# Experts: the second product as three float32r products of parts, and b1 added within gelu

**Trace summary.** How to read it: one execution, slowest core, us unless ns; L and a number is a source line. 1 busy time by engine, 2 the same in 40 slices (tenths; PEclk the granted TensorE clock), 3 DMA queues, 4 the chain that set the end, 5 groups by cost and what they waited for, 6 DMA issues and landing times. The chain is left out here.

```text
span 2124.9 us, 39009 instructions
## 1 busy us (share of the span) xinstructions
PE 1848.9 (87%) x12520; PEld 1017.7 (48%) x12520; DVE 1515.6 (71%) x3845; ACT 924.2 (43%) x1694; POOL 685.9 (32%) x852
## 2 busy tenths in 40 slices
PE   4899999999949995999999993799999999679990
PEld 2543333333238884466666672223333332268880
DVE  2678988888446664788888762878889888346665
ACT  1046666666812221444444441066666666512220
POOL 2221333331336663222222111222333331246660
PEclk9679999999969997899999996699999999889995
DMA  8436343331012224011110005436333330023227
GB/s 192 78 53 134 62 76 68 64 62 30 23 63 72 72 72 156 21 41 41 41 41 31 12 12 108 87 66 142 67 62 68 65 61 19 29 90 122 81 69 247
DMA packets 146420, 154.13 MB, mean 73 GB/s; under 512 B 18828, under 2 KB 134540, under 8 KB 145868
## 3 DMA queue, kind: packets, MB, share of 16 engines
q1 hardware_dynamic: 122406, 107.60, 22.8%
q0 software_dynamic: 12928, 34.49, 4.9%
q10 hardware_dynamic: 10886, 9.55, 2.0%
HBM read 86.75 MB, written 58.34 MB: 68 GB/s over the span
## 5 line engine op out<-in xcount | busy, mean ns | idle before, releaser
L615 DVE TENSOR_REDUCE f_M<-bank 128x1 f32<-128x512 f32 x1024 | 672.4, 685 | 186.9 <-PE bank L898 176.8
L525 ACT ACTIVATE f_PT<-bank 128x512 f32<-128x512 f32 x1024 | 565.9, 607 | 264.2 <-PE bank L917 259.5
L898 PE MATMUL bank<-f_KS,f_QS 96*128 96x512 bf16 x1024 | 410.2, 406 | 56.7 <-DVE f_M L615 27.1
L917 PE MATMUL bank<-f_QS,f_KS 99*128 99x512 bf16 x1024 | 382.9, 387 | 28.1 <-ACT f_PT L525 16.8
L917 PEld LDWEIGHTS bank<-f_QS,f_KS 99*128 99x128 bf16 x1024 | 100.0, 100 | 390.4 <-ACT f_PT L525 277.3
L927 PE MATMUL bank<-f_PT,f_V 128*32 128x512 f32 x2048 | 273.0, 603 | 0.0
L898 PEld LDWEIGHTS bank<-f_KS,f_QS 96*128 96x128 bf16 x1024 | 102.0, 100 | 178.6 <-DVE f_M L615 112.5
L1359 POOL TENSOR_TENSOR la_V<-la_VP,gate 128x512 f32<-128x512 f32 x32 | 41.2, 1287 | 309.7 <-ACT la_VP L1393 309.7
L1164 PE MATMUL bank<-f_room,f2m_gT 128*128 x568 | 137.8, 386 | 0.2
L1164 PE MATMUL bank<-f_room,f1m_gT 128*128 x568 | 137.7, 386 | 0.1
L454 POOL DMA_INDIRECT routed_rows<-f_AO,f_rows_i x128 | 123.5, 965 | 42.1 <-issue 42.1
(11 more groups left out here) (255 smaller groups left out, 3062.0 us busy)
## 6 DMA issues: line engine op xcount, KB each, us to landing
f_QS<-q_parts SPq DMA_DIRECT2D x192, 64.0 KB
f_KS<-k_parts SPq DMA_DIRECT2D x168, 64.0 KB
xr<-f_xr SPq DMA_DIRECT2D x16, 512.0 KB, 3.2
f_room<-in_L_ffn_w SPq DMA_DIRECT2D x2, 4096.0 KB, 21.2
fc_rows<-expert_rows SPq DMA_DIRECT2D x16, 512.0 KB, 10.9
la_rows<-expert_rows POOLq DMA_DIRECT2D x14, 512.0 KB, 5.2
q_parts<-f_q SPq DMA_DIRECT2D x16, 384.0 KB, 2.5
k_parts<-f_k SPq DMA_DIRECT2D x16, 384.0 KB, 2.5
```

Of the source, the lines that this page charges most:

```text
L525: act.activation(PT[:, i % 8, :], score_bank(e, i)[:, :], ACT.Exp).then_inc(probs_ready, 1)
L615: dve.tensor_reduce(M[:, t, h:h + 1], SCM[(a * SC + i) % 3][:, :], AX.X, ALU.max).then_inc(scm_drained, 1)
L898: pe.matmul(SCM[(a * SC + i) % 3][:, :], QS[par][0:K_MAX, h, t * P:(t + 1) * P], KS[par][0:K_MAX, h, :], start=True, stop=True).then_inc(s ...
L917: pe.matmul(score_bank(a, i)[:, :], KS[par][0:K_EXP, h, t * P:(t + 1) * P], QS[par][0:K_EXP, h, :], start=True, stop=True).then_inc(sce_fi ...
```

**Timings so far.**

- time, median of 3 runs: 2122.82 us (2121.97 to 2124.51)
- profiled execution: 2126.62 us, span 2124.9 us
- busy, share of the span: PE 87%, PEld 48%, DVE 71%, ACT 43%, POOL 32%
- second product of the experts, first to last start: 620.0 to 819.7 us and 1876.7 to 2076.7 us
- 700 to 750 us, within the experts: PE 50.00, PEld 44.41, DVE 32.26, ACT 10.75, POOL 32.53 us busy; clock 1.00

**Reference program.**

```python
probs = softmax(mla_out @ router_w + router_b)
topw, topi = top_k(probs, 2)                                   # E = 8 experts, two for each token
topw = topw / (topw.sum(-1, keepdims=True) + 1e-08)
h1 = einsum('bsd,edf->ebsf', mla_out, w1) + b1[:, None, None, :]   # D = 256, F = 512
h1 = gelu(h1, approximate=False)
h2 = einsum('ebsf,efd->ebsd', h1, w2) + b2[:, None, None, :]
ffn = hs + 0.3 * einsum('bse,ebsd->bsd', combine, h2)
```

**Patch.** gelu's result G and w2 are each split into a high part, which is a copy written as float32r, and the rest, which is the difference of the two. The second product becomes three products for each of the four pieces: high with high, high with the rest of w2, rest of G with high; all add up in the same PSUM tile. The parts of w2 are made at the beginning of `experts` in 8 chunks, by ScalarE (copy) and VectorE (subtraction, in place of w2). The parts of each tile are made by ScalarE (copy, after gelu) and VectorE (subtraction). gelu now reads PSUM in four instructions of 128 columns, each with its column of b1 as bias, and VectorE's addition of b1 goes. The pipeline gets a fourth stage: the second product of tile s-3 is in slot s. b2's load gets its own semaphore (`b2_loaded`), which is left out below.

```diff
...
@@ -1017,7 +1018,9 @@
     tables, OWN, KEEP, ASIDE = (routing[n] for n in ("tables", "OWN", "KEEP", "ASIDE"))
     LAT, RW = H * KPH, H * KPH + TAIL
     BASE = nth * NT
-    STAGES = 3
+    STAGES = 4
+    CHUNKS = E
+    CW2 = FC * D
     with ExitStack() as ctx:
         def sb(name, shape, dt=F32):
@@ -1028,7 +1031,10 @@
         XN, XT = sb("xn", [P, 2, RW]), sb("xT", [P, 2, P])
         W1 = sb("w1t", [P, 2, F])
-        Hb, GT = sb("hb", [P, 2, FC, P]), sb("gT", [P, 2, FC, P])
+        G = sb("g", [P, 2, FC, P])
+        GHI, GLO = sb("ghi", [P, 3, FC, P], F32R), sb("glo", [P, 3, FC, P], F32R)
+        W2HI = sb("w2hi", [P, E * CW2], F32R)
+        W2LO = w["w2"][:, :].bitcast(F32R)
         Y = sb("y", [P, 2, D])
         offset, dest = sb("offset", [P, NT]), sb("dest", [P, NT], I32)
         zero, pool_carrier = sb("zero", [P, 1]), sb("pool_carrier", [P, NT])
@@ -1036,7 +1042,8 @@
         x_loaded, xT_filled, xT_ready = [sem("x_loaded0"), sem("x_loaded1")], sem("xT_filled"), sem("xT_ready")
         w1_ready = sem("w1_ready")
-        h_filled, h_ready, gT_ready = sem("h_filled"), sem("h_ready"), sem("gT_ready")
+        h_filled, g_ready, ghi_ready, glo_ready = sem("h_filled"), sem("g_ready"), sem("ghi_ready"), sem("glo_ready")
+        w2hi_ready, w2lo_ready = sem("w2hi_ready"), sem("w2lo_ready")
         o_filled, y_ready = sem("o_filled"), sem("y_ready")
         y_stored = [sem("y_stored0"), sem("y_stored1")]
         offset_ready, target_ready, dest_ready, zeroed = (
@@ -1082,8 +1089,8 @@
                     wait(pool, h_filled, BASE + j - 1)
                     pool.tensor_copy(W1[:, buf, :], w["w1"][:, ds(e * F, F)]).then_inc(w1_ready, 1)
-                if tile(s, 2):
-                    j, buf = tile(s, 2)
+                if tile(s, 3):
+                    j, buf = tile(s, 3)
                     pool.wait_ge(y_ready, BASE + j + 1)
                     pool.tensor_tensor(pool_carrier[:, j:j + 1], zero[:, :], zero[:, :], ALU.add)
@@ -1093,13 +1100,25 @@
         @block.scalar
         def _(act):
+            act.wait_ge(w2_loaded, 16 * (nth + 1))
+            for n in range(CHUNKS):
+                part = slice(n * CW2, (n + 1) * CW2)
+                act.activation(W2HI[:, part], w["w2"][:, part], ACT.Copy).then_inc(w2hi_ready, 1)
             for s in SLOTS:
                 if tile(s, 1):
                     j, buf = tile(s, 1)
-                    act.wait_ge(h_ready, BASE + j + 1)
-
-                    wait(act, o_filled, BASE + j - 1)
-                    act.activation(GT[:, buf, :, :], Hb[:, buf, :, :], ACT.Gelu).then_inc(gT_ready, 1)
+                    e = act.value_load(tables[0:1, 0, j:j + 1], min_val=0, max_val=E - 1)
+                    act.wait_ge(h_filled, BASE + j + 1)
+
+                    wait(act, glo_ready, BASE + j - 1)
+                    for f in range(FC):
+                        last = act.activation(G[:, buf, f, :], HB[buf][:, f * P:(f + 1) * P], ACT.Gelu,
+                                              bias=w["b1"][:, ds(e * FC + f, 1)])
+                    last.then_inc(g_ready, 1)
+                    act.wait_ge(g_ready, BASE + j + 1)
+
+                    wait(act, o_filled, BASE + j - 2)
+                    act.activation(GHI[:, j % 3, :, :], G[:, buf, :, :], ACT.Copy).then_inc(ghi_ready, 1)
         @block.vector
         def _(dve):
@@ -1118,19 +1137,21 @@
                     dve.wait_ge(target_ready, BASE + j + 1)
                     dve.scalar_tensor_tensor(dest[:, j:j + 1], target[:, j:j + 1], KEEP[:, j:j + 1], ASIDE[:, j:j + 1],
                                              ALU.mult, ALU.add).then_inc(dest_ready, 1)
-                if tile(s, 1):
-                    j, buf = tile(s, 1)
-                    e = dve.value_load(tables[0:1, 0, j:j + 1], min_val=0, max_val=E - 1)
-                    wait(dve, gT_ready, BASE + j - 1)
-                    dve.wait_ge(h_filled, BASE + j + 1)
-                    dve.tensor_tensor(Hb[:, buf, :, :], HB[buf].rearrange("p (f t) -> p f t", t=P),
-                                      w["b1"][:, ds(e * FC, FC)].unsqueeze(2).to_broadcast([P, FC, P]),
-                                      ALU.add).then_inc(h_ready, 1)
+                if s < 2:
+                    for n in range(s * CHUNKS // 2, (s + 1) * CHUNKS // 2):
+                        part = slice(n * CW2, (n + 1) * CW2)
+                        dve.wait_ge(w2hi_ready, nth * CHUNKS + n + 1)
+                        dve.tensor_tensor(W2LO[:, part], w["w2"][:, part], W2HI[:, part], ALU.subtract).then_inc(w2lo_ready, 1)
                 if tile(s, 2):
                     j, buf = tile(s, 2)
+                    wait(dve, o_filled, BASE + j - 2)
+                    dve.wait_ge(ghi_ready, BASE + j + 1)
+                    dve.tensor_tensor(GLO[:, j % 3, :, :], G[:, buf, :, :], GHI[:, j % 3, :, :], ALU.subtract).then_inc(glo_ready, 1)
+                if tile(s, 3):
+                    j, buf = tile(s, 3)
                     e = dve.value_load(tables[0:1, 0, j:j + 1], min_val=0, max_val=E - 1)
                     if j == 0:
-                        dve.wait_ge(w2_loaded, 32 * (nth + 1))
+                        dve.wait_ge(b2_loaded, 16 * (nth + 1))
                     dve.wait_ge(o_filled, BASE + j + 1)
                     wait(dve, y_stored[buf], stored(j) - 16)
@@ -1147,22 +1168,24 @@
                 if tile(s, 1):
                     j, buf = tile(s, 1)
                     pe.wait_ge(w1_ready, BASE + j + 1)
-                    wait(pe, h_ready, BASE + j - 1)
+                    wait(pe, g_ready, BASE + j - 1)
                     pe.wait_ge(xT_ready, BASE + j + 1)
                     for f in range(FC):
                         last = pe.matmul(HB[buf][:, f * P:(f + 1) * P], W1[:, buf, f * P:(f + 1) * P], XT[:, buf, :],
                                          start=True, stop=True)
                     last.then_inc(h_filled, 1)
-                if tile(s, 2):
-                    j, buf = tile(s, 2)
+                if tile(s, 3):
+                    j, buf = tile(s, 3)
                     e = pe.value_load(tables[0:1, 0, j:j + 1], min_val=0, max_val=E - 1)
                     if j == 0:
-                        pe.wait_ge(w2_loaded, 32 * (nth + 1))
+                        pe.wait_ge(w2lo_ready, CHUNKS * (nth + 1))
                     wait(pe, y_ready, BASE + j - 1)
-                    pe.wait_ge(gT_ready, BASE + j + 1)
+                    pe.wait_ge(glo_ready, BASE + j + 1)
                     for f in range(FC):
-                        last = pe.matmul(OB[buf][:, 0:D], GT[:, buf, f, :], w["w2"][:, ds(e * (FC * D) + f * D, D)],
-                                         start=(f == 0), stop=(f == FC - 1))
+                        of = ds(e * CW2 + f * D, D)
+                        for n, (g, part) in enumerate(((GHI, W2HI), (GHI, W2LO), (GLO, W2HI))):
+                            last = pe.matmul(OB[buf][:, 0:D], g[:, j % 3, f, :], part[:, of],
+                                             start=(f == 0 and n == 0), stop=(f == FC - 1 and n == 2))
                     last.then_inc(o_filled, 1)
...
```

More of the change, by code:

```diff
@@ L20 @@
 F32 = mybir.dt.float32
+F32R = mybir.dt.float32r
 BF16 = mybir.dt.bfloat16
@@ L1007, in _, with experts @@
             run_turns(pe, turn, after_first=begin_folds, after_second=release_folds)
-def experts(nc, new_sem, tag, nth, xs, ys, bank, ident, w, w2_loaded, load_late, routing, dims, NT):
+def experts(nc, new_sem, tag, nth, xs, ys, bank, ident, w, w2_loaded, b2_loaded, load_late, routing, dims, NT):
     B, S, D, H, HD, KPH, E, F = dims
@@ L1784, in macaron @@
             sem("loaded"), sem("q_full_loaded"), sem("made"), sem("zeroed"), sem("diag"))
-        w2_loaded, xr_loaded = sem("w2_loaded"), sem("xr_loaded")
+        w2_loaded, b2_loaded, xr_loaded = sem("w2_loaded"), sem("b2_loaded"), sem("xr_loaded")
         def load_and_make():
@@ L1883, in load_b2 @@
                 def load_b2(sp):
-                    sp.dma_start(w["b2"][:, :], b2.rearrange("e d -> (e d)").partition_broadcast(P)).then_inc(w2_loaded, 16)
+                    sp.dma_start(w["b2"][:, :], b2.rearrange("e d -> (e d)").partition_broadcast(P)).then_inc(b2_loaded, 16)
                 def attend(fold):
@@ L1919, in load_late @@
                         sp.dma_start(XR[b][:, :, :], xr[b].rearrange("(t p) d -> p t d", p=P)).then_inc(xr_loaded, 16)
-                experts(nc, sem, tag + "m", nth, xs, ys, bank, ident, w, w2_loaded, load_late, routing, dims, NT)
+                experts(nc, sem, tag + "m", nth, xs, ys, bank, ident, w, w2_loaded, b2_loaded, load_late, routing, dims, NT)
                 if last:
```

**Predicted.** A two-slot loop in the experts, closed by GpSimd, was taken to bound the kernel; 15 us a pass gained less 7 lost at the start, 16 for both passes, gave 2107 us (2083 to 2131 in 8 of 10 cases).

**Outcome.** Run time stayed within half a per cent, down by 0.36%.

The changed kernel takes 2116.53 us (median of 8 runs) where the kernel before took 2123.24 us beside it: a ratio of 0.9964, with a 95% interval of 0.9953 to 0.9975. By the medians it is 6.7 us faster, by the ratio 7.6. The profiled execution of the kernel before took 2126.62 us, above its median, so the two profiles differ by more (10.2 us) than the medians do.

The account below looks back on a forecast made before the run.

Parts of the forecast that it names:

- What sets the pace: In the experts, a loop over two slots closed by GpSimd sets the pace: 5.63 us before, 5.27 after.
- The price of a float32r product: In the second product, float32r takes one pass: 12 records, some 1.6 us with drain instead of 1.96.
- The gain in the slots: In the experts' 70 slots a pass, 2.64 us a slot instead of 2.85: 0.21 less, 15 us a pass.
- The start: At the experts' start, eight VectorE subtractions, 10 us, delay the first second product by 7 us a pass.
- The sum: Over both passes of the experts, net gain of 8 us a pass, 16 in all, so 2107 us.
- The two ways to a slower kernel: Two cases in the experts that would end near 2240 or near 2140 us; chance of slower 0.21 in all.
- two passes for a float32r product: In the second product, float32r takes two passes like float32: 2.8 us, slot about 3.6, kernel near 2240 us.
- a ScalarE at 2.9 us a slot: In the experts' slots, ScalarE's work takes 2.9 us instead of the estimated 2.0 to 2.4; kernel near 2140 us.

**Why the forecast had the direction right and twice the gain.**

The kernel became 6.7 us faster, of 16 forecast. The main cause of the measured outcome is a gain and a loss that nearly cancel: the float32r products shorten the slots and bring 17.7 us (2118.77 us with float32 products against 2101.12 us with float32r ones, neither with a split of w2 at the start), and the split of w2 at the start of each pass takes 15.4 us back (2101.12 us without it, 2116.53 us with it; 13 by the ratios to the kernel before). The fourth stage and b1 within gelu are worth some 3.6 us by the medians, not clear of the noise. That the float32r products bring no more is due to GpSimd's copy of w1 behind the scatter: with w1 copied one slot earlier the changed kernel took 2088.55 us and the kernel before 2119.07 us, so that the same change was worth 30.5 us.

**What sets the pace: right.** The forecast took it that a loop over two slots sets the pace: first product, second product, addition of b2, scatter, copy of the next w1, first product. After the change it is still there, 0.91 + 1.72 + 2.68 = 5.31 us (5.27 forecast, 5.63 before), and with the copy moved ahead of the scatter the slots of pass 1 fell to 2.43 us. The second product is in that loop once for two slots, so only half of what it lost comes out. In the kernel before the loop held TensorE back by little: there the same move brought only 3.3 us. That 5.27 came so near is in part luck: the forecast shortened the second product alone, by 0.36 us, while it lost 0.24 and the way from the first product to the second, left at 1.00 us in the forecast, lost 0.09. The PSUM — Partial Sum Buffer page of the Trainium skill (Engine vs sequencer instructions) says that the queues of ScalarE, VectorE and GpSimd are strict FIFO; the trace agrees, the copy starting at 706.33 us as the scatter's 1.01 us from 705.31 end.

**The price of a float32r product: one pass, right, and a little low.** It was taken as one pass, 1.6 us for the twelve products of a tile. Each has one record where float32 has two, and from 702.60 to 704.32 they took 1.72 us, 1.66 us in the slot that does not wait (710.35 to 712.01). The FP8 and Floating Point Precision page of the Trainium skill (TensorE Precision Notes) says that true float32 takes four passes, high and low parts each with each. By that count an estimate for three single products is a quarter less; the trace agrees in direction only, from 1.96 to 1.72 us, an eighth less.

**The gain in the slots: the step that failed.** The forecast set the loop after, 2.64 us a slot, against a mean of the whole stage before, 2.85 us, and so got 0.21 us a slot and 15 us a pass. The loop after was right; the 2.85 was too large. Its 199.7 us run from the first record of the first tile's second product to the last record of the last tile's, so they hold a second product besides the 70 slots, and the first of them took 3.11 us where 1.9 to 2.0 is usual. By the additions of b2, one in each slot, the 70 slots took 197.0 us. Timeline and tile view of the kernel before, tile view of the kernel after:

```profile
619.98 3.11 PE L1164 MATMUL bank<-f_room,f1m_gT 128*128 x8
L1137 DVE TENSOR_TENSOR f1m_y<-bank,f_b x71: 424/425/426, 623.3 to 820.3; 128x256 f32<-128x256 f32 x71
L1158 DVE TENSOR_TENSOR f1m_y<-bank,f_b x71: 424/425/426, 629.2 to 814.8; 128x256 f32<-128x256 f32 x71
```

Like with like that is 2.81 us a slot before and 2.65 after (2.82 and 2.66 for the loop), 0.16 us less: 11.4 us in pass 1, 13.1 in pass 2 (197.5 to 184.4 us), 12 us a pass and not 15. Nor does all of it come from the float32r products, to which the forecast put it down. With float32 products, but with b1 within gelu and four stages, the slots of a pass already took 3.5 and 3.0 us less; the float32r products brought 8.9 and 9.5 us more (193.5 to 184.6 us and 194.5 to 184.9, without a split of w2). The forecast's 0.36 us for two slots would be 12.6 us a pass; the loop lost 0.25 us by the float32r products, from 5.56 to 5.31.

**The start: near.** Seven us later were forecast for a pass. By the trace the first addition of b2 came 7.4 us later in pass 1 (19.8 us after GpSimd's first instruction of the experts, 12.4 before the change) and 7.6 in pass 2. The split makes 6.6 and 7.1 us of it, as in the changed kernel without it the first addition came 13.2 and 12.7 us after that instruction. TensorE's granted clock is no part of the difference to the kernel before: each kernel ran its first second product in large part at the lower of its two levels (0.50, that is 1.2 GHz, from 612 to 620 us before the change and from 612 to 628 us after), in 3.11 us before and 2.90 us after (626.12 to 629.02). Without the split that product took 1.89 us (620.42 to 622.31) with a granted clock of 0.94 from 620 to 628 us, so about 1 us of the split's 6.6 in pass 1 is the clock. Rows from 620 to 628 us (busy us of PE, PEld, DVE, ACT and POOL, granted clock, DMA share, GB/s), before and after:

```profile
620.00:628.00 8.00, 8.00 (x41) 6.85 (x41) 3.87 (x13) 1.26 (x2) 3.19 (x6) 0.85 0.12 34
620.00:628.00 8.00, 4.80 (x22) 4.24 (x22) 6.68 (x14) 3.43 (x11) 0.95 (x1) 0.50 0.11 27
```

**The sum.** 11.4 gained and 7.4 lost in pass 1, 13.1 and 7.6 in pass 2 are 9.5 us for both, within the interval of the runs (5.3 to 10.0 us). The forecast had 15 and 7 a pass, 8 left over where less than 5 were: an error of 3 us in the larger of two close terms nearly doubles their difference.

**The two ways to a slower kernel: neither came.** They were two passes for a float32r product, of which the records show one, and a ScalarE at 2.9 us a slot. ScalarE was put at 2.0 to 2.4 us a slot, a register read included; from gelu to the end of the copy it took 705.45 to 707.26, 1.81 us, and between two tiles it was idle for 0.62 to 1.04 us, until TensorE's first product came, with its register read in that time.

**What to carry to other kernels.**

When one engine's work shrinks, count how often it stands in the loop that sets the pace: here the second product stands in it once in two slots, so half of what TensorE saved (its own work fell from 2.76 to 2.43 us a slot, the slot from 2.82 to 2.66) was spent waiting for a small copy that stood behind a scatter on GpSimd, and a third buffer, with the copy a slot earlier, was worth 28 us where the change was worth 6.7 (2116.53 to 2088.55 us). Compare the loop before with the loop after, not a stage's mean with a loop, and count slots from the same event to the same event. Set the preparation of constants at the head of a stage against the gain: here the first second product waited for it, and both passes together lost 13 to 15 us.

**What the runs showed of the hardware that was not expected.**

A float32r product of 256 columns follows the one before after 0.21 us at a granted clock of 0.50 (626.48, 626.69, 626.91) and after 0.12 us at 1.00 (703.20, 703.32, 703.44): twice the clock gave 1.8 times the rate. At the full clock one weight load of 0.19 us runs with each product. By the formula of the TensorE: Matmul & The Clock Gate page of the Trainium skill (Back-to-back issue gap), which is for a product by itself, an estimate is 0.109 us at the full clock; the measured 0.12, in a row of products with their weight loads, decides.

GpSimd's addition on a single column, 0.19 us in the median of 71, took 0.70 us where it met VectorE's subtraction of two SBUF tiles at the end of the experts. Timeline of the kernel after:

```profile
808.52 0.69 DVE L1149 TENSOR_TENSOR f1m_glo<-f1m_g,f1m_ghi 128x512 fp32r<-128x512 f32 x1
808.56 0.70 POOL L1096 TENSOR_TENSOR f1m_pool_carrier<-f1m_zero 128x1 f32<-128x1 f32 x1 [0.58 <-DVE f1m_y L1158]
```

It ends 0.05 us after the subtraction does. The SBUF — State Buffer page of the Trainium skill (SBUF: two separate sides) tells of an exclusive lock between a VectorE operation with two SBUF inputs and a GpSimd operation that reads SBUF; the trace agrees with it. In the slots themselves the subtraction falls upon the issue of the scatter (702.69 and 702.43 us), which stayed at 1.00 us.
